# The head of a fused AdaLN block: first-batch score maxima in pairs over four banks, third batch projected later, modulation rows in one bank

### Which function is being tuned?

```python
mod = (silu(c) @ wmod).reshape(8, 6, 1, 256)
sa, ca, ga, sb, cb, gb = (mod[:, i] for i in range(6))
ga = (2 * (ga >= 0) - 1) * maximum(abs(ga), 0.25)      # gb the same way
gb = (2 * (gb >= 0) - 1) * maximum(abs(gb), 0.25)
h = layernorm(x) * (1 + ca) + sa
x = x + ga * attention(h)      # softmax(q k^T / 4) v, 16 heads, then Wo
h = layernorm(x) * (1 + cb) + sb
x = x + gb * (routed_experts(h) + shared_expert(h))    # 14 experts, top 2
```

### What does the change do?

Batch 0's maxima are made for two heads at a time, and four banks (the two maxima banks and the two score banks) take them in turn. The projections of batch 0's keys and batch 1's queries are cut in halves between them; VectorE makes batch 0's low parts after the fourth and the eighth reduction. The high part of batch 0's maxima is sent by ScalarE's queue. Batch 2 (tokens transposed, queries, keys) and the values of batch 1 are made inside the first slot. The first slot has its own order of side work. The number of maxima ahead of the scores grows by a list, (1, 4, 2, 4, ...) per two steps. The modulation rows are made as four groups of 8 rows in one bank instead of two products of 512 columns in two banks; their gate arithmetic moves to the second slot. The loads of the modulation weights' rows (1 MB) and of the last x chunk (1 MB) are issued ahead of the moves. Low parts of queries of batch 1 are moved behind batch 0's maxima.

```diff
-MOD_STEPS = (4, 6)
-FIRST = 16
+FIRST_MAXIMA = (1, 4, 2, 4, 2, 4, 2, 2, 2, 4)
...
-        modr = h2[0:BATCH, 0:6, :].rearrange("b m d -> b (m d)")
+        modr, sgn, minus = h2[:, 0, :], h2[:, 1, :], h2[:, 2, :]
...
+        UNITS = SM + ST
...
         def maxima_at(step):
...
+            pair = step // 2
+            first = HEADS + sum(FIRST_MAXIMA[:pair])
+            if pair < len(FIRST_MAXIMA):
+                return tuple(range(first, first + FIRST_MAXIMA[pair]))
+            return tuple(range(min(step + LEAD, BATCH * HEADS), min(step + LEAD + 2, BATCH * HEADS)))
...
             load_x(2)
+            sp.dma_start(wmod[:, :, 2 * HID:6 * HID], wmod_src[:, :, 2 * HID:6 * HID]).then_inc(wmod_rows_in, 16)
+            load_x(3)
...
             move_queries(0)
             move_keys(0)
-            move_queries(1)
+            move_q_hi(1)
+            place_maxima(0)
+            move_q_lo(1)
             move_keys(1)
-            sp.dma_start(wmod[:, :, 2 * HID:6 * HID], wmod_src[:, :, 2 * HID:6 * HID]).then_inc(wmod_rows_in, 16)
-            load_x(3)
-            place_maxima(0)
             move_queries(2)
             move_keys(2)
...
-            def modulation_rows(n):
+            def modulation_rows():
                 for k in range(KC):
-                    mm = pe.matmul(MOD_ROWS[n][0:BATCH, :], siluc[:, k, :], wmod[:, k, (n + 1) * 512:(n + 2) * 512],
-                                   start=(k == 0), stop=(k == KC - 1))
+                    for p in range(4):
+                        mm = pe.matmul(C[mod_part(p), 0:HID], siluc[:, k, :], wmod[:, k, (p + 2) * HID:(p + 3) * HID],
+                                       start=(k == 0), stop=(k == KC - 1), tile_position=(0, 32 * p))
...
-            def first_max_unit(i):
-                e, pair = first_head(i)
-                if i == 0:
-                    pe.wait_ge(head_q_done, 2)
-                after(pe, head_k_done, (1, 2, 3, 4)[i // 4])
-                after(pe, max_done, i - 1)
-                rows = slice(32 * (pair // 2), 32 * (pair // 2) + 32)
+            def first_maxima(i):
+
+                e = first_head(i)[0]
+                pe.wait_ge(head_q_done, 1 if i == 0 else 2)
+                pe.wait_ge(head_k_done, 2 if i == 0 else 4)
+                after(pe, max_done, i - 2)
                 for qt in range(TPB):
-                    mm = pe.matmul(SM[i % 2][:, qt * SEQ:(qt + 1) * SEQ], head_q[rows, e, qt * P:(qt + 1) * P],
-                                   head_k[pair % 2][rows, e, :], start=True, stop=True, tile_position=(32 * (pair // 2), 0))
-                mm.then_inc(psMax, 1)
+                    for n in (i, i + 1):
+                        pair = first_head(n)[1]
+                        rows = slice(32 * (pair // 2), 32 * (pair // 2) + 32)
+                        mm = pe.matmul(UNITS[n % 4][:, qt * SEQ:(qt + 1) * SEQ], head_q[rows, e, qt * P:(qt + 1) * P],
+                                       head_k[pair % 2][rows, e, :], start=True, stop=True, tile_position=(32 * (pair // 2), 0))
+                mm.then_inc(psMax, 2)
...
-            pe.wait_ge(w_turned, 1)
+            pe.wait_ge(wq_scaled, 1)
+            project_heads(head_wq, ST[0], psHeadQ)
+            pe.wait_ge(w_turned, 2)
             project_q(0)
-            first_max_unit(0)
-            first_max_unit(1)
-            pe.wait_ge(w_turned, 2)
-            project_k(0)
-            for i in range(2, 6):
-                first_max_unit(i)
+            first_maxima(0)
+            project_k(0, tiles=(0,))
+            first_maxima(2)
+            project_k(0, tiles=(1,))
+            first_maxima(4)
             pe.wait_ge(cols_done, 3)
             turn_tokens(1, C)
-            project_q(1)
-            for i in range(6, 10):
-                first_max_unit(i)
+            first_maxima(6)
+            first_maxima(8)
+            project_q(1, tiles=(0,))
+            first_maxima(10)
+            project_q(1, tiles=(1,))
+            first_maxima(12)
+            first_maxima(14)
+            pe.wait_ge(hT_done, 4)
+            turn_maxima(0)
             project_k(1)
-            first_max_unit(10)
-            first_max_unit(11)
             pe.wait_ge(wv_in, 16)
             project_v(0, PV)
-            turn_tokens(2, C)
-            for i in range(12, HEADS):
-                first_max_unit(i)
-            project_q(2)
-            pe.wait_ge(hT_done, 6)
-            turn_maxima(0)
-            project_k(2)
-            pe.wait_ge(v_done, 1)
-            project_v(1, PV)
-            pe.wait_ge(q_lo, 4)
-            pe.wait_ge(k_lo, 4)
+
+            def beside_first_slot(h):
+
+                if h == 0:
+                    pe.wait_ge(m_lo, 1)
+                    turn_tokens(2, C)
+                    pe.wait_ge(v_done, 1)
+                    project_v(1, PV)
+                    project_q(2)
+                    project_k(2)
+                if h == 2:
+                    pe.wait_ge(k_lo, 6)
+                    project_v(2, B)
+                if h == 4:
+                    pe.wait_ge(wmod_rows_in, 16)
+                    modulation_rows()
+                if h == 5:
+                    pe.wait_ge(v_done, 3)
+                    turn_tokens(3, B)
...
```

More of the change, by code:

```diff
@@ L303, in split_of, with mod_part @@
             return (other_hi, other_lo) if b == 1 else (qk_hi[:], qk_lo[:])
[L305 to L309, removed]
+        def mod_part(p):
+            return slice(32 * p, 32 * p + BATCH)
         def m_bank(b):
@@ L379, in place_maxima, with move_queries, move_keys @@
+            def move_queries(b):
+                move_q_hi(b)
+                move_q_lo(b)
+            def move_keys(b):
+                move_k_hi(b)
+                move_k_lo(b)
             def place_maxima(b):
-                for done, part in ((m_hi, 0), (m_lo, 1)):
+                for done, part in ((m_hi, 0), (m_lo, 1)) if b > 0 else ((m_lo, 1),):
                     sp.wait_ge(done, b + 1)
@@ L415, in _ @@
                     move_queries(b + 2)
-                if b >= 1:
+                if b >= 2:
                     load_rows(b - 1)
@@ L419, in _ @@
                     move_keys(b + 3)
+                if b == 1:
+                    sp.wait_ge(modr_done, 3)
+                    for p in range(4):
+                        sp.dma_start(mod_scr[:, p * HID:(p + 1) * HID], modr[mod_part(p)]).then_inc(mod_stored, 16)
+                    sp.wait_ge(mod_stored, 16 * 4)
+                    load_rows(0)
                 if b + 1 < BATCH:
@@ L478, in project, with project_q, project_k @@
                 return mm
-            def project_q(b):
+            def project_q(b, tiles=(0, 1)):
                 pe.wait_ge(hT_done, (b + 1) * 2)
-                if b == 1:
-                    pe.wait_ge(head_q_done, 2)
-                if b == 2:
-                    pe.wait_ge(q_lo, 2)
+                after(pe, q_lo, 2 * b)
                 if b >= 3:
                     pe.wait_ge(m_lo, b - 1)
[L488 to L492, removed]
-                pe.wait_ge(hT_done, (b + 1) * 2)
[L494 to L500, removed]
+                for c in tiles:
+                    mm = project(b, wq, A, c)
+                if 1 in tiles:
+                    mm.then_inc(psQ, 1)
+            def project_k(b, tiles=(0, 1)):
+                pe.wait_ge(hT_done, (b + 1) * 2)
+                after(pe, k_lo, 2 * b)
+                for c in tiles:
+                    mm = project(b, wk, B, c)
+                if 1 in tiles:
+                    mm.then_inc(psK, 1)
             def project_v(b, out):
@@ L668, in _ @@
-            pe.wait_ge(hT_done, 6)
-            turn_maxima(0)
-            project_k(2)
-            pe.wait_ge(v_done, 1)
-            project_v(1, PV)
-            pe.wait_ge(q_lo, 4)
-            pe.wait_ge(k_lo, 4)
+            def beside_first_slot(h):
[15 more added lines that the diff above has]
+                    turn_tokens(3, B)
+                if h == 6:
+                    weigh(0, 0)
+                if h == 9:
+                    project_k(3)
+                if h == 10:
+                    weigh(0, 1)
+                if h == 12:
+                    turn_maxima(1)
+                if h == 13:
+                    weigh(0, 2)
+                if h == 15:
+                    project_q(3)
@@ L680, in _ @@
                     if h % 2 == 0:
-                        ahead_of = maxima_at(b * HEADS + h) + maxima_at(b * HEADS + h + 1)
+                        ahead_of = maxima_at(b * HEADS + h)
+                        beside = ahead_of[0:len(ahead_of) // 2 * 2][0:2]
                         for i in range(2):
                             for kt in range(TPB):
-                                for m in ahead_of[i:i + 1]:
+                                for m in beside[i:i + 1]:
                                     max_half(m // HEADS, m % HEADS, kt)
                                 score_half(b, h + i, kt)
+                    if h % 2 == 1:
```

(120 more changed lines are left out.)

48 lines of the change are left out of this document (16 added, 32 removed).

### Where does the old version spend its time?

One profiled execution on the slowest core, in us unless ns is written; L12 is line 12 of the kernel. 1 busy time (PEld: TensorE's weight loads), 2 busy tenths in 40 slices (PEclk: granted clock), 3 DMA queues, 4 the chain that ended last, 5 costly groups with the idle time before them and its releaser, 6 DMA issues.

```text
span 445.3 us, 7509 instructions
## 1 busy us (share of the span) xinstructions
PE 418.3 (94%) x2477; PEld 290.2 (65%) x2477; DVE 258.8 (58%) x570; ACT 175.1 (39%) x376; POOL 186.5 (42%) x201
## 2 busy tenths in 40 slices
PE   7979988999999998999989999999999999999876
PEld 7756754666676665566645465747777777777655
DVE  6834357877876868563544677732555565544343
ACT  2411144665665756473523432223434343322100
POOL 3331001505473516252000773070777777777300
PEclk9967689999999999998969999979999999999999
DMA  6364762352633434106601946651445544554196
GB/s 214 99 117 109 240 103 66 96 144 69 128 100 94 109 86 118 52 4 216 227 1 25 364 160 120 109 148 41 155 143 160 150 152 144 156 159 139 59 324 240
DMA packets 41465, 59.42 MB, mean 133 GB/s; under 512 B 5102, under 2 KB 35054, under 8 KB 41174
## 3 DMA queue, kind: packets, MB, share of 16 engines
q1 hardware_dynamic: 32534, 38.37, 32.1%
q0 software_dynamic: 5760, 17.70, 12.9%
q10 hardware_dynamic: 3136, 2.89, 1.9%
HBM read 33.87 MB, written 12.22 MB: 104 GB/s over the span
## 4 chain that ended last, share of the span: by engine, by line
PE 80%; DVE 12%; issue 3%; DMA 2%; ACT 1%; POOL 1%; SPq 1%; POOLq 0%; DVEq 0%; ACTq 0%
PE bank L828 12%; PE bank L476 9%; PE bank L843 9%; PE bank L755 8%; PE bank L538 6%; PE bank L576 5%; DVE mx L1137 5%; PE bank L770 4%; PE bank L604 3%; PE bank L526 3%; PE bank L879 2%; PE bank L505 2%; PE bank L562 2%; PE bank L836 2%; PE bank L818 2%
## 5 line engine op out<-in xcount | busy, mean ns | idle before, releaser
L931 ACT ACTIVATE probs<-bank 128x512 f32<-128x512 f32 x128 | 72.6, 597 | 57.5 <-PE bank L562 57.3
L1137 DVE TENSOR_REDUCE mx<-bank 128x2 f32<-128x512 f32 x112 | 74.0, 683 | 35.1 <-PE bank L538 34.6
L828 PE MATMUL bank<-wgu,hbT 128*128 x180 | 61.0, 462 | 0.0
L538 PE MATMUL bank<-kst,qst 48*128 48x256 f32 x224 | 48.9, 321 | 8.6 <-DVE mx L1137 8.0
L1586 POOL DMA_INDIRECT chosen<-ob,dest x45 | 44.9, 998 | 27.1 <-DVE ob L1452 16.2
L1578 POOL DMA_INDIRECT gathered<-h_rows,tok x45 | 44.6, 992 | 24.6 <-issue 13.4
L538 PEld LDWEIGHTS bank<-kst,qst 48*128 48x128 f32 x224 | 31.6, 185 | 32.7 <-issue 15.9
L562 PE MATMUL bank<-qst,kst 50*128 50x256 f32 x256 | 52.5, 320 | 0.0
L843 PE MATMUL bank<-wd,hgT 96*128 x180 | 46.4, 379 | 0.6 <-DVE hgT L1442 0.6
L1422 DVE TENSOR_TENSOR hg<-bsil,bank 128x176 f32<-128x176 f32 x45 | 15.2, 338 | 51.8 <-ACT bsil L1037 46.7
L843 PEld LDWEIGHTS bank<-wd,hgT 96*128 96x128 f32 x180 | 33.9, 189 | 12.8 <-issue 3.6
(11 more groups left out here) (198 smaller groups left out, 714.2 us busy)
## 6 DMA issues: line engine op xcount, KB each, us to landing
wgu<-in_wgu SPq DMA_DIRECT2D x2, 2464.0 KB
qst<-qk_hi SPq DMA_DIRECT2D x28, 128.0 KB, 3.1
kst<-qk_hi SPq DMA_DIRECT2D x28, 128.0 KB, 3.8
mod<-mod_scr SPq DMA_DIRECT2D x8, 384.0 KB, 3.8
wgu<-chosen SPq DMA_DIRECT2D x6, 512.0 KB, 8.4
wd<-in_wd SPq DMA_DIRECT2D x2, 1232.0 KB
h_rows<-h SPq DMA_DIRECT2D x8, 256.0 KB, 5.1
h_rows<-gates SPq DMA_DIRECT2D x8, 256.0 KB, 5.1
```

Source lines behind the costliest of these rows:

```text
L538: mm = pe.matmul(SM[e][:, qt * SEQ:(qt + 1) * SEQ], qst[b % STACKS][rows, pair, qt * P:qt * P + P], kst[b % STACKS][rows, pair, :], start= ...
L828: mm = pe.matmul(GU[u][:, 0:2 * INTER], hbT[u][:, k, :], wgu[:, k, ds(e, 1), :].rearrange("p o n -> p (o n)"), start=(k == 0), stop=(k == ...
L931: act.activation(probs[:, (g % 2) * 4 + j], ST[h % 2][:], ACT.Exp).then_inc(exp_done, 1)
L1137: dve.tensor_reduce(mx[b % 2][:, :, at], SM[e][:].rearrange("p (t k) -> p t k", t=TPB), AX.X, ALU.max).then_inc(max_done, 1)
```

### How fast was the old version?

| | |
|---|---|
| Median of three runs | 445.46 us |
| The profiled execution, its time and its span | 447.26 us, 445.3 us |
| TensorE (PE) busy | 418.3 us, 94% of the span |
| VectorE (DVE) busy | 258.8 us, 58% |
| ScalarE (ACT) busy | 175.1 us, 39% |
| GpSimd (POOL) busy | 186.5 us, 42% |
| Mean granted TensorE clock | 0.953 |
| Chain that ended last | PE 80%, DVE 12%, issue 3%, DMA 2% |

### What did the forecast say?

TensorE at a low clock was taken to bound the part ahead of the first slot. Starting 18.5 us earlier, less 6.5 us paid back, plus 3.1 and 1 us, nets 16 us; less 2 us, 431 us, range 424 to 440 us.

### Faster or slower?

The changed kernel took 432.92 us (median of four executions, 427.20 to 437.02), the kernel before 446.92 us beside it (444.49 to 449.79). The profiled execution took 431.02 us, its span was 429.2 us.

A forecast was written before the change was run, and what follows sets the result against it.

The forecast's parts named there:

- The start of the slot: Ahead of the first slot: batch 0's maxima turned and split near 36 us, so the slot begins about 18.5 us earlier.
- that VectorE sets the pace: Ahead of the first slot: VectorE's sixteen reductions (10.3 us) and four low parts (1.8 us) set the pace, ending near 31 us.
- the low clock ahead of the slots: Ahead of the first slot: TensorE's granted clock of 0.57, then 0.77, read as TensorE bounding the kernel badly there.
- The first slot pays back 6.5 us: First slot: batch 2's two projections and transposes and batch 1's values add about 6.5 us there at full clock.
- the forecast of 0.6 us: First slot: modulation rows fall from twice 1.88 us to about 0.6 us, half of a weighing, 3.1 us less.
- The 1 us of shorter waits: First slot: shorter waits may give 1 us.
- Later slots keep their work: After the first slot: later slots and the experts keep their work, with no gain or loss counted.
- The low clock follows into the slot, 2 us: First slot: 2 us taken off for TensorE's pauses between reductions and a low clock that may follow into the slot.
- The way to a slower kernel: First slot: 1 MB loads, late batch 1 keys and low clock give back all 18.5 us, about 448 us; slower: 0.04.

### Why was the prediction right, and where steps of it missed?

**The main cause.** The kernel is faster because batch 0's maxima are made in another order, in pairs that take four banks in turn. That leaves TensorE no pause until the last reductions, and its clock stays at the full level up to there. With batch 2's work and batch 1's values put back ahead of the first slot, the changed kernel has the same TensorE work there as the kernel before. From batch 0's query projection to the first scores it took 26.84 us at a clock of 1.00, the kernel before 39.55 us at 0.74. Of the 12.7 us, 11.2 us are TensorE's busy time for the same work and 1.5 us its idle time. That the banks are what this hangs on was seen by giving the pairs two banks again, with all the rest kept. That kernel took 443.01 us on one chip and 444.35 us on another, ratios of 0.9978 and 0.9995 to the kernel before, whose intervals hold 1; with four banks it took 432.92 and 433.23 us, ratios of 0.9599 and 0.9766. Its first slot began at 49.65 us, that with four banks at 36.70 us.

**How far that goes.** Pairs through two banks are not the old order. The kernel before made one head at a time and waited 2.9 us on the reductions; pairs through two banks waited 6.2 us, pairs through four 2.1 us. Without the 9.1 us that batch 2's work and batch 1's values took among them, the kernel before spent an estimated 30.4 us from batch 0's query projection to the first scores; the kernel with two banks spent 34.6 and 33.5 us on the same work. So it is worse in this part than the kernel before, and it doesn't show that the rest of the change is worth nothing: its third slot still began at 103.73 and 101.53 us, where the kernel before had 105.64 us. No run has the old order, one head at a time, with all else changed, and none puts the order of the moves and loads back alone, so their shares stay open.

**That it is the clock.** From batch 0's query projection to the first scores it took 34.6 us with two banks and 21.9 us with four. With useless transposes in the pauses of the two-bank kernel the clock stayed at full (1.00 from 20 to 50 us, where it was 0.50 for most of it), and the same stretch took 26.8 us. Of the 12.7 us, 7.8 us thus went with the low clock, in a second pair of traces 6.7 us (33.5 against 26.8 us); what is left, 4.9 us, is mostly waits, which differ by 4.1 us in the traces. The medians bear it out: 438.12 us with the filler and 444.35 us without, on one chip, with more work in the faster one. The Trainium skill, "TensorE: Matmul & The Clock Gate", section "A second HAM failure mode: psum-queue depth-cycling", tells of another kernel in which short idles between groups of matmuls send the clock back and forth. The trace of the kernel before agrees: with pauses of 0.9 to 1.2 us in this part its clock was 0.50 from 26 to 36 us, 1.00 from 39 to 45 us and 0.50 again from 48 to 51 us. The Trainium skill, "Perfetto Trace Analysis", section "Matmuls", wants independent groups turned through different banks, so that one is read while the next is made; the waits on the reductions agree, 6.2 us with two banks and 2.1 us with four.

**The start of the slot: right; that VectorE sets the pace: only at the end.** The prediction let VectorE's sixteen reductions and the low parts end near 31 us and the slot begin 18.5 us earlier, near 36 us. They ended at 31.4 us, and the slot began at 36.70 us, 18.1 us earlier. But up to 28.9 us the chain that ended last runs through TensorE, which had no pause there, and VectorE waited 1.9 us for it between the reductions; VectorE bound only the last 2.1 us, before the turn of the maxima. It read the low clock ahead of the slots (0.77 in the mean from 9.9 to 54.8 us, 0.94 after) as a sign that this part was badly bound; it didn't say that the pauses between the maxima were what the fall followed, nor that the low clock was almost the whole of what there was to gain (11.2 of 12.7 us).

**The first slot pays back 6.5 us: missed.** It was to be longer by batch 2's projections and transposes and batch 1's values, 6.5 us, less 3.1 us for the modulation rows and 1 us of waits, 2.4 us in all. It lasted 30.07 us after 29.99 us. The modulation rows fell from twice 1.88 us to 1.05 us, 2.7 us less; the forecast of 0.6 us was half of a weighing at 1.07 us, but both have sixteen records in the trace, so that a whole weighing was the measure. The 1 us of shorter waits did not come: TensorE's idle time in the slot was 3.8 us before and 3.7 us after. The rest of the added work was paid by what the sum left out: the clock in that slot rose from 0.94 to 1.00 (an estimated 1.8 us of 30), and two heads of maxima fewer are made there, 21 instead of 23; no run measured these two apart. Where batch 2's work stands is worth little up to there: put back ahead of the slot it moved the slot's start by 4.5 us and the next slot's by 0.6 us, in one execution each.

**Later slots keep their work: missed.** The second slot grew from 20.88 to 23.98 us. It makes 18 heads of maxima instead of 16 and holds 3.1 us of gate arithmetic on VectorE, whose busy time there rose from 15.1 to 19.4 us; TensorE's waits on reductions rose from 0.4 to 2.5 us. With the gates back in the first slot it took 22.40 us, so about half of the growth went with them; the two more heads of maxima are the likely rest, which no run has alone. This was to be read in the diff, where the gate arithmetic changes slots and the list of maxima changes too.

**The low clock follows into the slot, 2 us: seen, but ahead of it.** The prediction gave 2 us for pauses between the reductions. There were none between them; the one pause, 2.10 us at their end, was followed by a low clock from 31 to 34 us, in which batch 1's key projection took 3.12 us instead of 1.89 us, and when the same kernel ran again from 31 to 37 us, in which it took 3.62 us. In the first slot itself the clock was 1.00. The misses nearly cancel, so the total came out better than its terms, in part by luck: the forecast had 18.5 − 2.4 − 2 = 14 us, and the third slot began 14.9 us earlier (105.64 to 90.75 us). The medians differ by 14.0 us (446.92 and 432.92 us); the forecast of 431 us took its 14 us off the 445.46 us known then. By the ratio of 0.9599 the gain is 17.9 us, with an interval wide enough (12.0 to 23.8 us) to hold both.

**The way to a slower kernel did not happen.** The two loads of 1 MB ahead of the moves held up nothing ahead of the slot: neither TensorE nor VectorE waited for a transfer between the reductions. One wait of TensorE on the transfer of the next batch's maxima, 0.5 us at 66.1 us, was the whole of it.

**What stays open.** Behind the third slot's start every kernel does the same work, and the profiled executions took from 334.95 us at a clock of 0.99 to 344.80 us at 0.95. Why the clock is low there in some executions isn't explained by any run. It is up to 10 us, as large as the effects measured here, so differences such as the 0.6 us of batch 2's place or the 0.35 us of the gates' are told by single traces up to that place and not by the times.

### What carries over to other kernels?

Where one engine makes small groups and another reduces them, count the banks before anything else is rearranged: a group that fills every free bank makes the maker stand still until all of them are reduced. In these traces pauses of TensorE cost twice, first as waits and then at the low clock in the work behind them, and between the kernel before and the new order the second part was the larger: 11.2 us against 1.5 us. To tell the two parts apart, fill the pauses with work that nothing reads and compare the start of the next stage. Put one part back into the form that it had before, and not into a third one: the pairs through two banks told that the banks matter, and not what the old order cost. Judge a moved piece of work by when the stage after next begins: here 6.5 us of moved work shifted the nearest boundary by 4.5 us and the next by 0.6 us.

### What did the runs show of the hardware that was not expected?

- Useless transposes made a kernel faster: 438.12 us with 67 of them, 444.35 us without.
- After one unfilled pause of 0.66 us, in a stretch that was otherwise filled, the clock was low from 31 to 38 us. After a pause of 2.10 us in the same place of four executions it was low to 34 us in two, to 37 us in the third, and full in the fourth. The same instructions do not always get the same clock.
- One kernel's time spreads with its clock: the kernel before took from 440.01 us to 457.25 us in 19 executions on one chip, with mean clocks from 0.973 to 0.924.
- The modulation rows in four column groups of the array, sixteen records of 256 columns, took 1.05 us; in the old form, eight records of 512 columns, they took 3.8 us for the same number of columns. The Trainium skill, "TensorEngine Tiling (Array Packing)", section "Available Configurations", names the four column groups as tiles of one array; the trace agrees, with a weighing of sixteen in the same form at 1.07 us.
